# A bridge of matmuls of ones ahead of the first maxima of the heads, and a table of its own for the last two sequences

**Trace summary.** How to read it: one execution, slowest core, us unless ns; L and a number is a source line. 1 busy time by engine, 2 the same in 40 slices (tenths; PEclk the granted TensorE clock), 3 DMA queues, 4 the chain that set the end, 5 groups by cost and what they waited for, 6 DMA issues and landing times.

```text
span 1939.1 us, 20839 instructions
## 1 busy us (share of the span) xinstructions
PE 1667.5 (86%) x6481; PEld 729.4 (38%) x6481; DVE 1053.8 (54%) x1902; ACT 817.7 (42%) x1514; POOL 218.7 (11%) x201
## 2 busy tenths in 40 slices
PE   6679779989899998999899998999899979976893
PEld 2335435433443344334343344334443334322220
DVE  3434575747367644757376644856376726475301
ACT  1013202556146632655146632655246614652650
POOL 5003002100220013000210013000210021000000
PEclk6778858999889887989789888988789878896855
DMA  2000112020210311030200321030200220202001
GB/s 48 22 22 6 25 24 50 6 50 17 59 20 1 77 38 35 7 77 2 60 20 2 77 44 31 6 77 12 49 18 16 51 48 19 62 12 48 23 1 34
DMA packets 34003, 62.94 MB, mean 32 GB/s; under 512 B 16022, under 2 KB 18270, under 8 KB 33888
## 3 DMA queue, kind: packets, MB, share of 16 engines
q1 hardware_dynamic: 32800, 60.97, 14.9%
q0 software_dynamic: 1088, 0.53, 0.3%
HBM read 18.56 MB, written 4.53 MB: 12 GB/s over the span
## 4 chain that ended last, share of the span: by engine, by line
PE 50%; issue 26%; DVE 8%; SPq 7%; ACT 4%; DMA 3%; POOL 2%; DVEq 0%; POOLq 0%; ACTq 0%
PE ps L1252 49%; DVE mx L1198 3%; DMA kp<-k3l 3%; SPq L631 3%; SPq L605 2%; ACT p L933 2%; SPq L652 1%; POOL x L737 1%; DVE x L1147 1%; DVE mv L1050 0%; POOL mv L730 0%; SPq L613 0%; DMA invw<-inverse_sums 0%; DVE mx L1194 0%; DVE x L1152 0%
## 5 line engine op out<-in xcount | busy, mean ns | idle before, releaser
L1198 DVE TENSOR_REDUCE mx<-ps 128x1 f32<-128x512 f32 x1024 | 645.0, 682 | 292.8 <-PE ps L1252 292.5
L933 ACT ACTIVATE p<-ps 128x512 f32<-128x512 f32 x1024 | 552.9, 601 | 358.3 <-PE ps L1252 356.1
L1252 PE MATMUL ps<-kp,qp 48*128 48x512 f32 x1024 | 439.6, 537 | 111.8 <-DMA kp<-k3l 83.7
L1252 PE MATMUL ps<-qp,kp 49*128 49x512 f32 x1024 | 410.0, 505 | 22.6 <-ACT p L933 17.9
L1252 PEld LDWEIGHTS ps<-qp,kp 49*128 49x128 f32 x1024 | 178.8, 207 | 369.9 <-ACT p L933 226.0
L1252 PE MATMUL ps<-p,vt 128*32 128x512 f32 x2048 | 309.7, 680 | 4.8 <-ACT p L933 4.2
L1252 PEld LDWEIGHTS ps<-kp,qp 48*128 48x128 f32 x1024 | 188.9, 214 | 232.7 <-issue 125.0
L898 ACT ACTIVATE p<-ps 128x512 f32<-128x512 f32 x128 | 76.4, 597 | 231.8 <-PE ps L1252 226.6
L1252 PE MATMUL ps<-p,vT 128*128 128x512 f32 x256 | 158.3, 715 | 0.0
L769 POOL TENSOR_TENSOR acc<-acc,p 128x512 f32<-128x512 f32 x96 | 123.6, 1287 | 179.2 <-ACT p L898 178.9
L1194 DVE TENSOR_REDUCE mx<-ps 128x1 f32<-128x512 f32 x128 | 85.8, 687 | 50.1 <-PE ps L1252 49.8
(11 more groups left out here) (187 smaller groups left out, 1458.8 us busy)
## 6 DMA issues: line engine op xcount, KB each, us to landing
qp<-q3h SPq DMA_DIRECT2D x128, 64.0 KB, 2.6
kp<-k3h SPq DMA_DIRECT2D x128, 64.0 KB, 2.5
xin<-in_x SPq DMA_DIRECT2D x8, 512.0 KB, 5.4
x<-inverse_sums SPq DMA_DIRECT2D x8, 512.0 KB, 3.6
acc<-inverse_sums SPq DMA_DIRECT2D x16, 256.0 KB, 3.6
qp<-q3l SPq DMA_DIRECT2D x64, 64.0 KB, 2.5
kp<-k3l SPq DMA_DIRECT2D x64, 64.0 KB, 2.6
x3a<-x SPq DMA_DIRECT2D x8, 512.0 KB, 4.1
```

The lines of the kernel that those rows point to most:

```text
L933: a.activation(p3[:, s % 2, i, :], ps[:, SB + (u + 1) % 3, :], ACT.Exp).then_inc(sem("p3_ready"), 1)
L1198: v.tensor_reduce(mx3[:, i, c, h:h + 1], ps[:, bank, :], AX.X, ALU.max).then_inc(sem("mx3_ready"), 1)
L1252: return nc.tensor.matmul(o, l, r, start=start, stop=stop)
```

**Starting point.**

- median of 3 runs: 1956.65 us (1952.14 to 1960.46)
- profiled execution: 1940.89 us, its span 1939.1 us
- mean granted TensorE clock: 0.832
- TensorE matmuls busy: 1667.5 us, 86% of the span
- VectorE / ScalarE / GpSimd busy: 54% / 42% / 11%
- chain that ended last: PE 50%, issue 26%, DVE 8%, SP queue 7%

**Computes.**

```python
# L2: attention with one head of 128 channels
alpha = jnp.einsum('bci,bcj->bij', q, k) * C ** (-0.5)
alpha = jax.nn.softmax(alpha, axis=-1)
out = jnp.einsum('bcj,bij->bci', v, alpha)
# L3: attention with 8 heads of 16 channels
attn = jnp.einsum('bhdi,bhdj->bhij', q, k) * temp[None]
attn = jax.nn.softmax(attn, axis=-1)
out = jnp.einsum('bhdj,bhij->bhdi', v, attn)
...
x = _L0_conv_ref(x, ...)   # non-local block
x = _L1_conv_ref(x, ...)   # wavelet block
x = _L2_conv_ref(x, ...)
x = _L3_conv_ref(x, ...)
```

**Change tried.** The steady table's only filler, one matmul of ones in lap 85, goes away. Nine stand in lap 4 instead, ahead of the lap with the first maxima of the heads. A new table LAST, a copy of the steady one without any filler, is used for b = 7 and b = 8.

```diff
 STEADY = {
     ...
-    "fill": "...0100...",   # lap 85: 1, all others 0
+    "fill": "00009000...",  # lap 4: 9, all others 0
 }
+LAST = {
+    ...                     # every entry as in STEADY
+    "fill": "00000000...",
+}

     def __call__(self, bt, stage, k):
-        name = stage if self.plan is STEADY_PLAN else f"{stage}.{bt.b + bt.off}"
+        name = f"{stage}.{bt.b + bt.off}" if self.plan is FIRST_PLAN else stage

+    def is_last(self):
+        return isinstance(self.b, int) and self.b >= B - 1

+LAST_PLAN = Plan(LAST, (1, None, 0), 3)

     def window(bt):
-        at.plan = STEADY_PLAN
+        at.plan = LAST_PLAN if bt.is_last() else STEADY_PLAN
```

More of the change, by code:

```diff
@@ L176 @@
     },
-    "fill": "00000000000000000000000000000000000000000000000000000000000000000000000000000000000001000000000000000000000000000000000000000000000000000000000000000000000000000000",
+    "fill": "00009000000000000000000000000000000000000000000000000000000000000000000000000000000000000000000000000000000000000000000000000000000000000000000000000000000000000000",
+}
+LAST = {
+    "laps": 164,
+    "scores2": (0, 1, 2, 3, 4, 5, 6, 7, 8, 9, 10, 11, 12, 13, 14, 15),
+    "values2": (1, 2, 3, 4, 5, 6, 8, 8, 10, 11, 12, 12, 13, 14, 15, 16),
+    "copy2": (8, 16),
+    "den2": (9, 17),
+    "inv2": (10, 18),
+    "spread2": (12, 20),
+    "out2": (16, 26),
+    "base2": 0,
+    "rec2": (9, 17),
+    "vt": (0, 86),
+    "packed": (2, 86),
+    "tiles": ("00000222222122230011111111111101111110111111111110211110200111110000000000000000000000000000000000000000000000000000000000000000000000000000000000000000000000000000",
+              "00000000000000000000000000000000000000000000000000000000110000011011111112111000000000000000000000000000000000000000000000000000000000000000000000000000000000000000",
+              "00000000000000000000000000000000000000000000000000000000000000000000000000000000000000000000111111111111112111111111111111111111111111110011221111122121000000000000"),
+    "turned": {"DVE": (64, 77, 152), "PE": (66, 81, 156), "ACT": (66, 81, 156), "SP": (67, 82, 157)},
+    "moved": (82, 110),
[8 rows of a table added]
+        },
+        "DVE": {
[6 rows of a table added]
+        },
+        "ACT": {
[6 rows of a table added]
+        },
+        "Pool": {
+            "L1": {0: 0},
+            "Q2": {4: 14},
+            "Q3": {4: 48},
+            "TL": {8: 84},
+            "L0": {26: 144},
+            "HN": {4: 5},
+        },
+        "SP": {
+            "L1": {0: 0},
+            "Q2": {0: 0},
+            "Q3": {0: 0},
+            "TL": {15: 93},
+            "L0": {0: 93, 18: 131, 29: 148, 30: 151},
+            "HN": {0: 0, 2: 1, 3: 2},
+        },
+    },
+    "fill": "00000000000000000000000000000000000000000000000000000000000000000000000000000000000000000000000000000000000000000000000000000000000000000000000000000000000000000000",
 }
```

**Outcome.** New time over old: 1.0073, so slower.

| | before | after |
|---|---|---|
| median | 1956.42 us (1937.62 to 1988.38, 20 runs) | 1968.64 us (1957.02 to 1984.61, 20 runs) |
| ratio | | 1.0073, 95% interval 1.0047 to 1.0099 |
| profiled execution's span | 1939.1 us | 1978.1 us |
| granted clock in it | 0.832 | 0.813 |

The change makes the kernel 0.73% slower. Ratios are worked out from the single runs, without those over 1.5% above the fastest of their kernel; they are not the quotients of the medians, which here would be 1.0062. The two profiled executions are not typical: that of before is among its fastest runs, that of after among its slowest, so their spans differ by 39 us where the medians differ by 12. What they show of one place can be read; their sum can't.

What follows compares the result with a forecast made beforehand. TensorE stands still in lap 5 for kp's packing DMAs, so only the clock could gain: 2 x 3.9 plus 3.9 to 8 us, against 0.5 to 2 us in b = 0, about 13 us, giving 1944 us (1929 to 1958).

Steps and rivals of the forecast that it cites:

- I expect the clock to be held in b = 3 and 4: At the kp waits of 6.0 and 5.7 us, the fill keeps the clock up, gaining 2 x 3.9 us.
- 0.5 to 2 us in b = 0: Cost set against the gain in b = 0, which has no wait for the packing DMAs of kp.
- The waits stay, and the work ahead of them is hidden.: Lap 5's kp DMA waits, 83.7 us in eight, don't depend on TensorE; nine matmuls, 2.2 us, fit inside.
- Dropping the single matmul of lap 85 gives or takes under 3 us.: Removing lap 85's filler changes the time by under 3 us either way over nine sequences.
- The strongest way to the other side, 1968 us,: Clock still falls everywhere; the lap without filler loses it in several sequences, about 3 us each. Slower by over 0.5%: 0.06.

**Why the prediction was wrong.**

The forecast was 1944 us, some 13 us faster; measured were 1968.64 us, 0.73% slower (1.0047 to 1.0099). The kernel goes through one sequence of laps for each b = 0 to 8. In each, up to b = 7, TensorE comes to the first maxima of the heads, matmuls of kp and qp, and from b = 1 on it waits there for the DMAs that pack kp.

**The main cause of the outcome.** The nine matmuls make the kernel slower: with them, and the filler of lap 85 put back, it took 1970.5 us, ratio 1.0067 (1.0033 to 1.0101). Without any matmul of ones in these sequences it took 0.9979 of before (0.9941 to 1.0018), so neither the dropped filler nor the new table is the cause. The one sequence for which a cost is seen is b = 0, where no wait hides them: in b = 0 alone they cost 0.43% (0.17 to 0.69%), 8.4 us; the medians differ by 4.9 us. Of this 2.07 us are their own, seen in the timeline as the distance from the attention's values to the first maxima, 1.65 us before and 3.72 us after. The rest goes with the granted clock, whose mean over the runs was 0.819 with them in b = 0 and 0.823 without; that is 20 us more of low clock, worth up to half of that where TensorE is busy. In two of the four traces with the nine in b = 0 the clock stayed low there for 37.5 us, and b = 0 took 240.5 and 240.7 us; in the other two it took 233.5 and 233.7, and 231.2 on average in the four traces with no matmul of ones in lap 4 of b = 0. That the nine set off this long stretch is argued, not shown. Nor is the share of b = 0 in the whole: with the nine in b = 0 and b = 6 the ratio was only 1.0023 (0.9989 to 1.0058). In b = 1 to 5 they brought nothing that would pay for it: ratios 1.0042 (1.0002 to 1.0082) and 0.9988 (0.9955 to 1.0021) in two trials of the same kernel. How the rest of the loss divides between b = 6, which was never filled alone, and b = 1 to 5 stays open, the more so as the parts were timed on another chip than the whole.

**The step that failed: "I expect the clock to be held in b = 3 and 4".** The sum was 2 x 3.9 us for these two and 3.9 to 8 us for one of b = 1, 2 and 5. The clock was held in none of them. In four traces with the nine in b = 1 to 5 it fell in all 20 sequences. In b = 3 after, it only fell later, 0.3 us behind the first maxima in place of 2.5 us ahead of them, and so all of its low stretch lay on saturated work. I had read from three sequences of the trace before that the clock falls 3.4 to 5 us after idleness began, and taken a wait of 3.9 us for safe. One of the readings was off: a granted clock of 0.57 over the 2 us from 952 puts the fall of b = 3 at 952.3, not 952.9, 3.5 us after idleness began and not 4, so that two of the three delays were shorter than the 3.9 us that were to be left. But a shorter wait would not have been safe either. In the four traces with nine the waits left in b = 3 and 4 were 3.5 to 4.4 us (4.35 in b = 3 after), and the clock fell 0.3 to 1.1 us after TensorE had gone on. The delay itself came out much as read: with nine or 24 matmuls in b = 1 to 5 all 27 falls came 2.9 to 5.3 us after idleness began. But in 15 of them TensorE was back at work by then, in three after waits of only 1.65 to 2.05 us. What failed is the step from "the wait ends before the clock would fall" to "the clock is held". With 24 matmuls in the place of nine it fell in the seven sequences that had 2.0 to 3.9 us left from the last start ahead of the wait to the first behind it, and was held in the three that had 0.3 to 1.5 us. The Trainium skill, "TensorE: Matmul & The Clock Gate", Part 1 on the HAM clock gate, says that half rate is the default state and that activity releases it, that the kernels measured there showed nothing between the two rates, and that the monitor runs freely and doesn't start over with the kernel, so that the moment of a change varies. The traces agree as far as they go: outside transitions the windows show 0.50 or 1.00, and in b = 2 of the four traces with nine matmuls there the fall came 1.4, 1.6, 2.9 and 3.4 us ahead of the first maxima. A delay read from three falls was no threshold.

**"0.5 to 2 us in b = 0".** As the matmuls' own time this was right, 2.07 us. As the cost of b = 0 it was mis-sized: 8.4 us. By the medians it is 4.9 us, also more than the term. The term left out that the clock could be lost for longer behind them.

**The waits stay, and the work ahead of them is hidden.** Nearly right. The DMA waits went from 83.7 to 74.4 us, and with nine matmuls there b = 1 to 5 took 2.3 us more up to the first maxima, all five together and over four traces each, not nothing.

**"Dropping the single matmul of lap 85 gives or takes under 3 us."** Nothing speaks against it, though the interval is wider than 3 us: without any filler in the steady sequences the kernel took 0.9979 of before (0.9941 to 1.0018). The profile alone suggested otherwise, since 90 to 140 us behind the first maxima, around that lap, the clock of after was low for 139.7 us against 92.2 us. The run refuted it.

**The strongest way to the other side, 1968 us,** had the time by luck and half of the mechanism: the clock did fall everywhere. But it charged the loss to the filler dropped from lap 85, and the run without any filler showed that this costs nothing measurable.

**What to carry to other kernels.**

Work that is there to keep TensorE's clock up did so here only where it covered the whole of a wait, or nearly: with nine matmuls the clock fell at all 20 waits, with 24 at 7 of 10, and was held only where no more than 1.5 us stayed empty, and even these 24, kept to the sequences with a wait, moved the kernel to 0.9987 (0.9954 to 1.0020), which is no measurable gain. Look first for a repetition of the loop that has no such wait, as b = 0 here, because there the filler is plain path. And don't take the length of a low clock stretch from one trace to a cause: undo the suspected part alone and time it.

**What the runs showed of the hardware.**

The clock can fall while TensorE is saturated. In b = 0 of after it fell at 414.7 and stayed low for 37.5 us. Windows of TensorE around the fall (stretch, length, busy (instructions), granted clock, DMA share, GB/s):

```profile
400.00:410.00 10.00, 9.48 (x48) 1.00 0.01 2
410.00:414.70 4.70, 4.70 (x24) 1.00 0.02 3
414.70:420.00 5.30, 5.30 (x14) 0.50 0.00 0
```

The last idle time ahead of the fall is a pause of 0.52 us, 11.8 us earlier. Before, the same pause stands at the same place of b = 0, and the clock stayed at 1.00 for the 17 us behind it. The rows, after and before:

```profile
402.87 1.12 PE L1318 MATMUL ps<-hn,wqkv 128*128 128x512 f32 x2 [0.52 <-DVE k3l L1144]
397.21 1.12 PE L1252 MATMUL ps<-hn,wqkv 128*128 128x512 f32 x2 [0.52 <-DVE k3l L1078]
```

The fall came so in two of four traces with nine matmuls in b = 0, and in none of the other six traces. What sets it off wasn't tried.

- At a wait, too, the clock can fall when TensorE is back at work: in 15 of the 27 falls in b = 1 to 5 with nine or 24 matmuls there it came 0.3 to 2.9 us behind the first maxima, the shortest of these waits being 1.65 us.
- The low stretch at the same wait has several lengths: in b = 1 to 5 of the eight traces with nine or no matmuls there it ended between 7.5 and 18.6 us behind the first maxima.
- Two executions of the same instructions can differ by 7 us in a single sequence: with nine matmuls in b = 0 and the filler of lap 85 in place, b = 0 took 240.7 us in one trace and 233.5 us in another, of two kernels that differ only from b = 1 on.
- The same kernel in two trials of 12 runs had ratios of 1.0042 and 0.9988 to the kernel before, each interval some 0.3 to 0.4% to either side; the medians lay 1.8 us above and 7.1 us below that of before.
